# Routing each batch row inside the attention segment ahead of a mixture-of-experts stage, and scattering its rows into expert pages there

## Chip, cores and metric

One core of a Trainium2 chip (trn2) runs the whole program as one launch. The metric is the device time of one execution in microseconds (us); lower is better.

## What is computed

A decoder of four layers on x of shape 4 x 512 x 128 in float32 (four batch rows of 512 tokens, 128 features). Each layer is attention, cross attention and a feed-forward part, each followed by a residual sum and a layer norm. The feed-forward parts of the last three layers are mixtures of experts, and they are what the change is about:

```python
# layer 1: 8 experts, 1 chosen;  layer 2: 16 experts, 2 chosen;
# layer 3: 31 experts, 3 chosen, and one shared expert
probs = softmax(x @ Wr + br)
vals, idx = top_k(probs, K)
y = sum over the K chosen e of  vals[e] * (act(x @ W1[e] + b1[e]) @ W2[e] + b2[e])
x = layernorm(x + y)              # layer 3 adds the shared expert as well
```

The hidden width is 512 in layers 1 and 2 (ReLU) and 128 in layer 3 (GELU). The attention has 16 heads of 8 features.

## The kernel before

The program is a row of blocks, each ended by a barrier of all engines: a setup block, then `segment` 1 (all attention of layers 0 and 1), `routed_experts` 1, `segment` 2, `routed_experts` 2, `group_attention`, `segment` 3 (one narrow cross attention for each batch row) and `routed_experts` 3. "Stage" below means a `routed_experts` block.

A `segment` runs four chains of jobs, one for each batch row u. A planner (`Plan`) puts every step on a due time, plays the engines through with estimated durations, and so writes the order of instructions of each engine; each engine then goes through its own list strictly in order. Batch rows end one after another; the last step of each is `back_evac` (L1461), a ScalarE copy of the normalised, transposed row to `xT`.

A stage is written by hand. Its head does all routing of the 2048 tokens at once: logits on TensorE (L1902, L1905), softmax and top-k on VectorE over 16 tiles of 128 tokens (L2062 to L2098), the rank of each token within its expert by matmuls with a triangular matrix (L1917 to L1924), the first page of each expert (L2112 to L2131), and the place of each token in a DRAM buffer `sorted` made of pages of 128 rows, one expert to a page (L2133 to L2140). GpSimd then scatters the 128-token tiles by one indirect DMA each (L2249): 16 in stage 1, 32 in stage 2, 48 in stage 3. A row carries 128 features, the gate and the token's id. The gates are turned (L1930) and multiplied with the second biases (L1945), and VectorE adds that to x (L2182); TensorE goes no further until this is done for all four rows.

Then comes the loop over NT pages: 23, 47 and 78. For page i, in each engine's own order:
- SyncE loads the weights of the page's expert into one of 5 slots (514 KB a page in stages 1 and 2, 128.5 KB in stage 3, L1882), as soon as page i-5 is through its second matmul.
- ScalarE first issues the load of the rows of page i+5 into one of 7 slots `x_in` (`rows_in`, L2020), then copies the turned rows of page i+1 out of PSUM (L2026), then does its half of the activations of page i (L2040).
- TensorE turns page i+2 (L1955), does the first matmuls of page i+1 (L1965), then the second ones of page i (L1980).
- VectorE does its half of the activations of page i (stages 1 and 2, L2205), then `finished(i-1)`: the target row index by two small bit operations (L2191, L2196) into `y_slot`, with the gate multiplied onto the result between them (L2193); then it counts `y_ready` up (L2198).
- GpSimd waits for `y_ready` and scatters the result into `by_token` by an indirect DMA (L2254), whose landing counts one of 5 `y_sent` up.

The wait of `rows_in` is what keeps a slot from being overwritten too early:

```python
def rows_in(n):
    since(act, t_full, n - X_SLOTS + 1)
    since(act, y_ready, n - X_SLOTS + 1)     # page n-7 multiplied
    act.dma_start(x_in[:, n % X_SLOTS], sorted_x[n * P:(n + 1) * P, :])...
for i in range(NT):
    rows_in(i + X_SLOTS - 2)                 # n = i + 5, so page i-2
```

After the loop the results are read back by token, summed and normalised.

Of the kernel before, what the change touches and what calls it, by code (L numbers as in the profile page):

```python
# [7 lines left out]
F32 = mybir.dt.float32  # L8
# [23 lines left out]
LP = LH * LD  # L32

# [13 lines left out]
    + [("iota", 80), ("ids", B * QT), ("lane", 1), ("dump1", 1), ("dump2", 1), ("dump3", 1)]  # L47
# [98 lines left out]
OPENS = ("q", "k", "v", "rq", "rk", "rows", "gather", "turn", "out", "back", "hidden")  # L146
# [31 lines left out]
class Plan:  # L178


    def __init__(self, chains, turns):
        self.at = []
        self.jobs = []
# [10 lines left out]
        while any(self.chains):  # L194
            for u, chain in enumerate(self.chains):
                while chain and chain[0].kind != "att":
                    self.light(chain.pop(0))
# [11 lines left out]
    def light(self, job):  # L209
# [24 lines left out]
        elif job.kind == "mlp":  # L234
# [5 lines left out]
            self.finish(job, t + 14.5)  # L240

# [109 lines left out]
    def needs(self, item):  # L351
# [82 lines left out]
        if task == "post_c":  # L434
            return [("root", x, 1)]
        if task == "back":
# [14 lines left out]
    def engines(self, item):  # L451
# [16 lines left out]
        if task in ("q_split", "root"):  # L468
            return ("POOL",)
        if task in ("k_evac", "v_evac", "o_copy", "turn_evac", "back_evac", "gelu"):  # L470
            return ("ACT",)
        if task in ("q_evac", "rq_evac", "rk_evac", "split", "share", "mix", "quant_a", "quant_b", "quant_c", "post_a", "post_b",
                    "post_c"):
# [10 lines left out]
    def closes(self, item):  # L484

        task, x = item[0:2]
        closed = {"o_copy": "values", "share": "gather", "mix": "local", "post_a": "out", "gelu": "hidden"}.get(
# [46 lines left out]
    def length(self, engine, item):  # L534
# [10 lines left out]
        if engine == "DVE":  # L545
# [3 lines left out]
                    "quant_b": 3.6, "quant_c": 4.0, "post_c": 1.4, "k_split": 2.2 if task != "k_split" or x.att.wide else 1.0}[task]  # L549
        if engine == "ACT":  # L550
            short = {"k_evac": 0.33, "v_evac": 0.26} if task in ("k_evac", "v_evac") and not x.att.wide else {}
            return short.get(task, 2.0 if task == "gelu" else 0.6)
        if engine == "POOL":
            return 2.8 if task == "root" else 1.3 if task == "k_split" and not x.att.wide else 3.8
        return 0.0

    def passes(self, item):
# [25 lines left out]
        if task == "values":  # L583
# [4 lines left out]
                         "turn": 0.6, "back": 0.6, "local": 2.3, "hidden": 0.9,  # L588
# [131 lines left out]
def build(nc, io):  # L720
    ctx = ExitStack()
    with ctx:
# [28 lines left out]
        y_slot = sb("y_slot", [P, 5, 1], I32)  # L751
# [40 lines left out]
        pick = sb("pick", [P, QT, 32])  # L792
        gates = sb("gates", [P, B, QT, 32])
        r1 = sb("r1", [P, QT])
        e_b2 = sb("e_b2", [32, 3, D])

# [21 lines left out]
        sorted_rows = [nc.dram_tensor(f"sorted{li}", ((B * QT * top + n_exp - 1) * P, D + 2), F32, kind="Internal").ap()  # L818
# [3 lines left out]
        def clear_sorted_rows():  # L822
# [9 lines left out]
            assert n == CLEARS  # L832

# [168 lines left out]

        bias_kept = [False] * K_SLOTS

        def segment(plan, weights, meanwhile=None, rest_needed=False):
# [35 lines left out]
            q_roped_no, k_roped_no = numbered("DVE", "rq_evac"), numbered("DVE", "rk_evac")  # L1041
# [1640 lines left out]
```

## Time and profile before

| | us |
|---|---|
| median of 3 runs | 2512.96 (2501.08 to 2529.7) |
| profiled execution, its own time | 2522.71 |
| its span, first to last instruction | 2520.9 |
| mean granted TensorE clock (share of full) | 0.87 |

Lines of the trace give start and duration in us, the engine (PE and PEld are TensorE's matmuls and weight loads, DVE VectorE, ACT ScalarE, POOL GpSimd, SP SyncE; ACTq and SPq are DMA issues in those queues), the source line, tiles written and read, and in brackets how long the engine stood idle before it and what ended that.

### The profile page before, as it was taken

The page shows a single profiled execution, that of the slowest core. Times are in us where ns is not written, and L with a number is a line of the kernel's source. Part 1 is how long each engine was busy: PE and PEld are TensorE (multiplying, and loading weights), DVE is VectorE, ACT ScalarE, POOL GpSimd, SP SyncE. Part 2 cuts the span into 40 slices and gives each one's busy share as a digit, 9 for nine tenths or more (in the row PEclk, how much of TensorE's full clock was granted, in tenths as well). Part 3 has the DMA queues.
Part 4 walks back from the last instruction along what each step waited for, and adds up shares of the span by engine and source line. Part 5 has one row for each costly group of instructions (what it writes and reads, how often), then busy time and mean ns, then how long its engine had stood idle before and what let it go on. Part 6 is the DMA issues. An engine that isn't in the chain of part 4 may idle for free. (4 is left out here: it accounts for less than half of the span.)

```text
span 2520.9 us, 44062 instructions
## 1 busy us (share of the span) xinstructions
PE 2059.6 (82%) x15299; PEld 1045.7 (41%) x15318; DVE 1479.7 (59%) x3239; ACT 1162.7 (46%) x2245; POOL 590.5 (23%) x879
## 2 busy tenths in 40 slices
PE   4799999997799999577999999886495997895372
PEld 1233355543333334373554444443492344333252
DVE  5778766657887854256665646444256766437134
ACT  1477766562177765131565566742142442252041
POOL 4111112113411101233021111111540000202673
PEclk8799999999899999686998989887697999896586
DMA  4400011010101100161010100101591000100275
GB/s 146 188 27 27 27 40 38 22 29 1 51 27 32 28 15 16 48 228 51 27 39 22 28 21 11 37 16 50 171 339 38 1 1 1 45 17 17 66 215 150
DMA packets 135672, 148.30 MB, mean 59 GB/s; under 512 B 30033, under 2 KB 120593, under 8 KB 134174
## 3 DMA queue, kind: packets, MB, share of 16 engines
q1 hardware_dynamic: 97374, 100.77, 13.5%
q10 hardware_dynamic: 30272, 28.61, 3.5%
q0 software_dynamic: 7808, 16.10, 1.8%
q8 instruction: 125, 2.05, 0.3%
q14 instruction: 93, 0.76, 0.1%
HBM read 72.43 MB, written 26.99 MB: 39 GB/s over the span
## 5 line engine op out<-in xcount | busy, mean ns | idle before, releaser
L1413 ACT ACTIVATE probs<-psE 128x512 f32<-128x512 f32 (+2 forms) x1248 | 699.6, 584 | 410.6 <-PE psE L1150 189.5
L1550 DVE TENSOR_REDUCE maxima<-psM 128x2 f32<-128x1024 f32 (+4 forms) x640 | 677.7, 1081 | 350.7 <-PE psM L1220 137.6
L1243 PE MATMUL psE<-q_stack,k_stack 53*128 53x512 bf16 (+3 forms) x1152 | 372.8, 361 | 46.1 <-ACT probs L1413 35.5
L1220 PE MATMUL psM<-k_stack,q_stack 51*128 51x512 bf16 (+3 forms) x1280 | 351.6, 350 | 10.1 <-DVE maxima L1550 7.5
L1243 PEld LDWEIGHTS psE<-q_stack,k_stack 53*128 53x128 bf16 x1152 | 98.2, 94 | 244.4 <-ACT probs L1413 156.0
L1698 POOL TENSOR_SCALAR pool_t<-mean_var 128x4 f32<-128x4 f32 x60 | 15.0, 251 | 670.2 <-DVE mean_var L1475 666.5
L1220 PEld LDWEIGHTS psM<-k_stack,q_stack 51*128 51x128 bf16 x1280 | 102.6, 98 | 165.2 <-issue 89.7
L2254 POOL DMA_INDIRECT by_token<-probs,y_slot x148 | 141.8, 958 | 118.2 <-DVEq L2198 99.3
L2026 ACT COPY probs<-psE 128x128 f32<-128x128 f32 x148 | 39.4, 266 | 267.3 <-PE psE L1955 173.5
L1150 PE MATMUL psM<-masks_bf,ident_bf 64*128 64x128 bf16 (+2 forms) x832 | 156.4, 271 | 5.1 <-DMA k_stack<-k_parts 4.9
L1150 PE MATMUL psE<-masks_bf,ident_bf 64*128 64x128 bf16 (+2 forms) x960 | 156.9, 249 | 0.0
L1263 PE MATMUL psB<-probs,values 128*32 128x256 f32 (+3 forms) x1728 | 155.2, 431 | 1.4 <-ACT probs L1413 0.9
L1263 PE MATMUL psA<-probs,values 128*32 128x256 f32 (+3 forms) x1600 | 150.0, 447 | 2.8 <-ACT probs L1413 1.7
L995 POOL CAST k_parts<-work 128x512 bf16<-128x512 f32 (+2 forms) x29 | 12.6, 434 | 404.3 <-issue 237.3
L1150 PEld LDWEIGHTS psE<-masks_bf,ident_bf 64*128 64x128 bf16 x960 | 94.3, 98 | 28.7 <-issue 4.1
L1243 PE MATMUL psE<-q_stack,kc_stack 53*77 53x512 bf16 x256 | 96.8, 434 | 10.4 <-ACT probs L1413 9.3
L995 POOL CAST q_parts<-work 128x512 bf16<-128x512 f32 x36 | 22.1, 614 | 348.1 <-DVE work L1504 208.4
L1965 PE MATMUL psM<-probs,values 128*128 128x128 f32 x476 | 83.6, 300 | 24.6 <-issue 17.6
L1150 PEld LDWEIGHTS psM<-masks_bf,ident_bf 64*128 64x128 bf16 x832 | 81.1, 101 | 29.0 <-issue 15.6
L1965 PEld LDWEIGHTS psM<-probs,values 128*128 128x128 f32 x476 | 66.8, 202 | 39.5 <-issue 22.0
L2249 POOL DMA_INDIRECT sorted<-probs,slot_i x48 | 55.2, 1150 | 99.6 <-DVEq L2142 85.9
L1273 PE MATMUL psB<-masks_bf,ident_bf 128*128 128x512 bf16 x245 | 66.6, 428 | 12.6 <-DVE ot L1583 8.6
(477 smaller groups left out, 3610.0 us busy)
## 6 DMA issues: line engine op xcount, KB each, us to landing
q_stack<-q_parts SPq DMA_DIRECT2D x432, 64.0 KB
values<-experts_dram SPq DMA_DIRECT2D x40, 514.0 KB, 4.8
values<-experts_dram SPq DMA_DIRECT2D x79, 128.5 KB, 2.0
k_stack<-k_parts SPq DMA_DIRECT2D x156, 64.0 KB
hid<-experts_dram SPq DMA_DIRECT2D x15, 514.0 KB, 4.8
work<-experts_dram SPq DMA_DIRECT2D x15, 514.0 KB, 4.9
sorted<-hid ACTq DMA_DIRECT2D x7, 1024.0 KB, 10.7
c_values<-sorted ACTq DMA_DIRECT2D x78, 65.0 KB
```

Source lines behind the costliest of these rows:

```text
L995: me.mark(engine.tensor_copy(out[:, 0, 0:n], src[:, 0:n]))
L1150: last = nc.tensor.matmul(view, ident_bf[lo:lo + 64, side, 0:view.shape[0]], both[lo:lo + 64, side, at:at + wide].unsqueeze(1) .to_broadca ...
L1220: out, len(heads), keys, lo, max_mask(c, t), lambda i, to, start, stop: nc.tensor.matmul(to, q_stack[lo:lo + R_MAX, job.a % Q_SLOTS, pair_ ...
L1243: lambda h, to, start, stop: nc.tensor.matmul(to, ks[lo:lo + R_END, pairs[h], k * P:k * P + c.kn], q_stack[lo:lo + R_END, job.a % Q_SLOTS, ...
L1263: last = nc.tensor.matmul(x_bank[b][32 * j:32 * j + 32, q0:q1], vs[:, k, 2 * pair + hb, :], probs[:, (e.key0 + k) % 2, j, q0:q1], start=k ...
L1273: nc.tensor.matmul(x_bank[b][:, :], ident_bf[:, 0, :], masks_bf[:, 0, 0:S], start=True, stop=True)
L1413: nc.scalar.activation(probs[0:c.kn, m % 2, heads[0]:heads[-1] + 1, q0:S], psE[0:c.kn, n % 2, 0:len(heads) * (S - q0)].rearrange("p (h q) ...
L1550: nc.vector.tensor_reduce(top, psM[:, at:at + len(banks), 0:per * keys].rearrange("p b (h k) -> p b h k", h=per), AX_X, ALU.max, negate=Tr ...
L1965: last = nc.tensor.matmul(psM[:, 2 * (i % 2) + f // 2, f % 2 * P:(f % 2 + 1) * P], w[:, f * P:(f + 1) * P], x_turned[:, i % 2], start=True ...
L2026: nc.scalar.copy(x_turned[:, i % 2], psE[:, i % 2, 0:P]).then_inc(t_taken, 1)
L2249: nc.gpsimd.indirect_dma_start(sorted_x, bass.IndirectOffsetOnAxis(ap=slot_i[:, j, g:g + 1], axis=0), rows_of[j][:, g, :], None).then_inc( ...
L2254: nc.gpsimd.indirect_dma_start(by_token, bass.IndirectOffsetOnAxis(ap=y_slot[:, i % Y_SLOTS, :], axis=0), y_out[:, i % Y_SLOTS], None).the ...
```

## The change

Routing becomes a job of each batch row, `Job("route", u)`, at the end of its chain in the segment ahead of the stage; a class `Routing` holds its state. Its steps join the planner's lists: `stage` (GpSimd copies the row's features into the staging rows), `logits`, `pick_a`, `soft`, `pick_b`, `ranks`, `slots`, and for the first three batch rows `scatter`. The fourth row's scatters (4, 8 and 12 of them) open the stage. Experts get their pages batch row by batch row, so a page table is extended as rows come (`before`, `tiles`, `open_row`, `owner`).

The staging rows have two places in stages 1 and 3 and one in stage 2; `slot_free` makes a later batch row wait, on VectorE and on GpSimd, until all scatters of all earlier rows have landed.

Free places in the pages now hold spill ids: a DMA of single 4-byte words writes them once early in segment 1 (`spill_sorted_rows`, 128 words for each of the 148 pages). So the target index of a result row is read straight from its slot in `x_in`: the two bit operations are gone from `finished`, the result's scatter takes its indices from `x_in`, and `rows_in` waits for that scatter's landing. In stages 1 and 2 turning the gates and the bias sums stay at the head, where they now follow the barrier at once; in stage 3 they and the shared expert move into the loop after pages 4, 12, 20, 28.

```diff
+            def slot_free(self, eng, u):
+                if u >= len(self.rows_at):
+                    eng.wait_ge(self.placed, 16 * QT * self.top * u)
...
+    def route(self, job):
...
+        for j in range(self.top):
+            self.put(t - 1.0 + j, "stage", job, j)
+        self.put(t, "logits", job)
+        self.put(t + 1.5, "pick_a", job)
+        self.put(t + 2.3, "soft", job)
+        self.put(t + 2.8, "pick_b", job)
+        self.put(t + 6.0, "ranks", job)
+        self.put(t + 7.0, "slots", job)
+        if len(self.routes) < B:
+            for i in range(self.top * QT):
+                self.put(t + 12.0 + 1.1 * i, "scatter", job, i)
...
+            def pick(self, me, u):
...
+                self.slot_free(me.eng, u)
...
+                        elif task == "pick_b":
+                            dve.wait_ge(route_exped, routed_no["soft"][job])
+                            routing.pick(me, job.u)
+                            dve.sem_inc(route_picked, 1)
+                        elif task == "slots":
+                            src, free = wait_full(dve, job, "ranks")
+                            routing.place(me, job.u, src, free)
+                            dve.sem_inc(route_placed, 1)
+                            routing.list_pages(me, job is plan.routes[-1])
+                            routing.keep_gates(me, job.u)
...
+                        elif task == "stage":
+                            j = item[2]
+                            pool.wait_ge(turn_ready, turned_no[plan.before[job]])
+                            if j == 0:
+                                routing.slot_free(pool, job.u)
+                            me.mark(nc.gpsimd.tensor_copy(routing.row_tile(job.u, j)[:, :, 0:D], xt[:, job.u]))
...
+        def spill_sorted_rows():
+            nc.scalar.wait_ge(cleared, 16 * CLEARS)
+            nc.scalar.wait_ge(ids_made, len(spills))
+            for rows_of_stage, ids in zip(sorted_rows, spills):
+                to = rows_of_stage.rearrange("(p r) w -> p r w", p=P).bitcast(I32)
+                nc.scalar.dma_start(to[:, :, D + 1:D + 2], ids.unsqueeze(2), ...).then_inc(cleared, 16)
...
                     def rows_in(n):
-                        since(act, t_full, n - X_SLOTS + 1)
-                        since(act, y_ready, n - X_SLOTS + 1)
+                        if n >= X_SLOTS:
+                            wait_loaded(act, y_sent, n - X_SLOTS)
...
                     def finished(i):
                         dve.wait_ge(down, i + 1)
                         if i >= Y_SLOTS:
                             wait_loaded(dve, y_sent, i - Y_SLOTS)
-                        me.mark(nc.vector.tensor_tensor(to, x_row.bitcast(I32)[:, D + 1:D + 2], keep_i[:, i:i + 1],
-                                                        ALU.bitwise_and))
-                        nc.vector.tensor_scalar(y_out[:, i % Y_SLOTS], (psA, psB)[i % 2][:, 0:D], x_row[:, D:D + 1],
-                                                None, ALU.mult)
-                        me.wait()
-                        me.mark(nc.vector.tensor_tensor(to, to, dump_i[:, i:i + 1], ALU.bitwise_or))
-                        me.wait()
-                        dve.sem_inc(y_ready, 1)
+                        nc.vector.tensor_scalar(y_out[:, i % Y_SLOTS], (psA, psB)[i % 2][:, 0:D],
+                                                x_in[:, i % X_SLOTS, D:D + 1], None, ALU.mult).then_inc(y_ready, 1)
...
                 def _(pool):
-                    pool.wait_ge(copied, top)
-                    for j in range(top):
-                        pool.wait_ge(placeable, j + 1)
-                        for g in range(G):
-                            nc.gpsimd.indirect_dma_start(...)
+                    for i in range(QT * top):
+                        routing.scatter(B - 1, i)
                     for i in range(NT):
                         pool.wait_ge(y_ready, i + 1)
                         nc.gpsimd.indirect_dma_start(
-                            by_token, bass.IndirectOffsetOnAxis(ap=y_slot[:, i % Y_SLOTS, :], axis=0),
+                            by_token, bass.IndirectOffsetOnAxis(ap=x_in[:, i % X_SLOTS, D + 1:D + 2].bitcast(I32), axis=0),
                             y_out[:, i % Y_SLOTS], None).then_inc(y_sent[i % Y_SLOTS], 16)
```

## Rows read from the trace of the kernel before

**Rows 1.** Loops, heads: us; busy PE, PEld, DVE, ACT, POOL; clock; DMA share; GB/s.
```profile
1071.00:1123.00 52.00, 47.42 (x391) 46.71 (x391) 25.22 (x115) 18.96 (x69) 21.95 (x23) 0.92 0.76 257
1801.00:1897.00 96.00, 91.83 (x799) 90.89 (x799) 51.54 (x235) 38.13 (x141) 45.05 (x47) 0.97 0.89 303
2386.00:2490.00 104.00, 72.42 (x390) 56.58 (x390) 38.36 (x234) 42.76 (x156) 74.77 (x78) 0.84 0.70 194
1031.70:1071.00 39.30, 17.80 (x113) 15.52 (x113) 12.90 (x48) 4.56 (x7) 15.59 (x16) 0.54 0.22 73
1733.00:1801.00 68.00, 18.56 (x113) 16.31 (x113) 23.80 (x61) 6.42 (x7) 31.13 (x32) 0.54 0.27 94
2279.00:2386.00 107.00, 35.82 (x153) 25.44 (x153) 50.50 (x75) 11.84 (x13) 54.48 (x48) 0.56 0.12 37
```

**Rows 2.** Timeline of the loop of stage 1, one page from its `rows_in` on.
```profile
1085.33 0.33 ACTq L2020 DMA_DIRECT2D work<-sorted  x1
...
1085.92 0.63 ACT L2040 ACTIVATE probs<-psM,hid 128x128 f32<-128x128 f32 x2
...
1087.40 1.06 PE L1980 MATMUL psB<-hid,probs 128*128 128x128 f32 x8
...
1088.49 0.16 DVE L2191 TENSOR_TENSOR y_slot<-work,hres 128x1 int32<-128x1 int32 x1 [0.28 <-PE psB L1980]
1088.57 0.34 DVE L2193 TENSOR_SCALAR probs<-psB,work 128x128 f32<-128x128 f32 x1
...
1089.12 0.33 ACTq L2020 DMA_DIRECT2D work<-sorted  x1
...
1089.31 0.95 POOL L2254 DMA_INDIRECT by_token<-probs,y_slot  x1 [0.94 <-DVEq L2198]
```

**Rows 3.** Timeline of the loop of stage 1, at its beginning.
```profile
1073.23 1.92 PE L1965 MATMUL psM<-probs,hid 128*128 128x128 f32 x8
```

**Rows 4.** Scatters of `by_token`: two first ones, seven last ones of stage 1.
```profile
L2254 POOL DMA_INDIRECT by_token<-probs,y_slot x2: 953/954/956, 1079.6 to 1081.7; - x2
...
DMA to landing us min/median/max: 4.3/4.3/4.3
L2254 POOL DMA_INDIRECT by_token<-probs,y_slot x7: 953/956/959, 1110.2 to 1121.5; - x7
...
DMA to landing us min/median/max: 2.2/2.8/5.5
```

**Rows 5.** Timeline of the loop of stage 3: `rows_in` of two pages apart.
```profile
2394.99 0.33 ACTq L2020 DMA_DIRECT2D c_values<-sorted  x1
...
2397.15 0.33 ACTq L2020 DMA_DIRECT2D c_values<-sorted  x1
```

**Rows 6.** Scatters of `by_token` in stage 3 and who waited for them.
```profile
L2254 POOL DMA_INDIRECT by_token<-probs,y_slot x78: 954/959/968, 2390.4 to 2487.8; - x78
...
  DVE y_slot L2191: 20.5, 25
```

**Rows 7.** Timeline of the head of stage 1: VectorE, gates turned, last bias sum.
```profile
1040.00 0.29 DVE L2076 TENSOR_REDUCE probs<-probs 128x16 f32<-128x128 f32 x1
...
1043.36 3.57 PE L1930 MATMUL psM<-pack,gates 128*8 128x128 f32 x16
...
1055.97 0.69 DVE L2182 SCALAR_TENSOR_TENSOR yt<-xt,psE 128x512 f32<-128x512 f32 x1 [1.02 <-PE psE L1945]
```

**Rows 8.** Last copies of batch rows: two of segment 2, two of segment 3.
```profile
1676.28 0.59 ACT L1461 COPY xT<-psB 128x512 f32<-128x512 f32 x1
...
1732.34 0.59 ACT L1461 COPY xT<-psB 128x512 f32<-128x512 f32 x1 [11.48 <-PE psB L957]
...
2239.07 0.58 ACT L1461 COPY xT<-psB 128x512 f32<-128x512 f32 x1
...
2278.29 0.59 ACT L1461 COPY xT<-psB 128x512 f32<-128x512 f32 x1 [8.69 <-PE psB L957]
```

**Rows 9.** DMA queues: packets, MB, share of 16 engines' span.
```profile
q1 hardware_dynamic: 97374, 100.77, 13.5%
```

More of the change, by code:

```diff
@@ L143, in __init__ @@
         self.exp_time = 2.9 if not self.wide else {None: 11.3, "causal": 9.5, "tril2": 8.5}[masks]
-OPENS = ("q", "k", "v", "rq", "rk", "rows", "gather", "turn", "out", "back", "hidden")
+OPENS = ("q", "k", "v", "rq", "rk", "rows", "gather", "turn", "out", "back", "hidden", "logits", "ranks")
 def pair_and_half(c, g, j):
@@ L435, in needs @@
             return [("root", x, 1)]
+        if task in ("logits", "pick_a", "stage"):
+            old = self.routes[:self.routes.index(job)][-1:]
+        if task == "logits":
+            return [("back_evac", before)]
+        if task == "pick_a":
+            return [("logits", x)] + [("slots", j) for j in old]
+        if task == "soft":
+            return [("pick_a", x)]
+        if task == "pick_b":
+            return [("soft", x)]
+        if task == "ranks":
+            return [("pick_b", x)]
+        if task == "slots":
+            return [("ranks", x)]
+        if task == "stage":
+            return [("post_b", before)] + [("scatter", j, self.top * QT - 1) for j in old]
+        if task == "scatter":
+            return [("slots", x), ("stage", x, self.top - 1)]
         if task == "back":
@@ L486, in closes @@
         task, x = item[0:2]
-        closed = {"o_copy": "values", "share": "gather", "mix": "local", "post_a": "out", "gelu": "hidden"}.get(
+        closed = {"o_copy": "values", "share": "gather", "mix": "local", "post_a": "out", "gelu": "hidden",
+                  "pick_a": "logits", "slots": "ranks"}.get(
             task, task[:-5] if task.endswith("_evac") else None)
@@ L1372, in _ @@
                                 tokens_out(pe, out, xT[:, job.u], w, bias).then_inc(full, 1)
+                        elif task == "logits":
+                            n, u = routing.n, job.u
+                            wait_freed(pe, plan.before[job], "back")
+                            out, full = bank_x(job, "logits")
+                            nc.tensor.matmul(out[:, 0:QT * n].rearrange("p (t e) -> p t e", e=n), ones[0:3, :],
+                                             row(f"br{routing.li}").unsqueeze(1).to_broadcast([3, QT, n]), start=True,
+                                             stop=False)
+                            for t in range(QT):
+                                tokens = xT_tiles[:, t, u] if routing.late else xT[:, u, t * P:(t + 1) * P]
+                                last = nc.tensor.matmul(out[:, t * n:(t + 1) * n], tokens, col(f"wr{routing.li}"),
+                                                        start=False, stop=t == QT - 1)
+                            last.then_inc(full, 1)
+                        elif task == "ranks":
+                            pe.wait_ge(route_picked, routed_no["pick_b"][job])
+                            out, full = bank_x(job, "ranks")
+                            routing.rank_picks(out, job.u).then_inc(full, 1)
                         elif task == "back":
@@ L1662, in _ @@
                         if task == "q_split":
+                            if later is not None and job.a == 2:
+                                number_spills(pool)
                             if job.att.rope:
@@ L1809, in routed_experts @@
                 x_in = words(flat_c, 0, X_SLOTS, RW)
[L1810 to L1812 removed]
+                gatesT = work[0:32]
             else:
```

595 lines of the change are left out of this document (340 added, 255 removed).

## Prediction

> **What bounds the kernel now.** I read the busy time by stretch first, then the timeline inside the loops, then the scatters' landing times, because the change touches two kinds of places: the heads of the three expert stages and their page loops. The heads take 39.3, 68.0 and 107.0 us, and in them no engine is busy for more than about half [rows 1]: each is one chain from the last batch row's copy over logits, VectorE's routing and GpSimd's scatters to the first page. The loops take 52, 96 and 104 us [rows 1].
>
> What bounds the loops is the point on which all hangs. In stage 1, ScalarE issues `rows_in` at 1085.33, its activations of that page start at 1085.92, TensorE's second matmuls at 1087.40, VectorE's `finished` at 1088.49, and the `rows_in` two pages on starts at 1089.12, right behind the `y_ready` of this page [rows 2]. So the chain closes on itself every two pages: 1089.12 - 1085.33 = 3.79 us, or 1.895 a page, and TensorE, busy 47.4 of 52 us [rows 1], is full at the same pace. In stage 3 the same chain takes 2397.15 - 2394.99 = 2.16 us for two pages [rows 5], 1.08 a page; there GpSimd's scatters set the pace, 78 of them from 2390.4 to 2487.8, or (2487.8 - 2390.4)/77 = 1.27 us [rows 6]. ScalarE is in order: whatever `rows_in` waits for, the copy and the activations behind it wait for too, and TensorE and VectorE for those.
>
> **Part 1, the wait of rows_in (loops, slower).** The change keeps the place and the page of this wait and puts the landing of the page's scatter in place of `y_ready`. Since the wait for the earlier event already closes the chain in the trace, a wait for a later event of the same page must lengthen it. The new chain for two pages:
>
> - From `rows_in` to VectorE's `finished`: 1088.49 - 1085.33 = 3.16 us [rows 2]. In it TensorE still queues behind its own previous page; with slack that falls away, some 0.3 us by my estimate (bounds 0 and 0.5).
> - The gate multiply, 0.34 us, which today lies between the two bit operations [rows 2]. They go, and of the 0.63 us from `finished` to the next `rows_in` that is all that stays.
> - From its end to the scatter's start: today 1089.31 - 1088.91 = 0.40 us [rows 2], the second bit operation in it; I take 0.3 (bounds 0 and 0.4).
> - The landing L, counted from the scatter's start. The trace has 2.2 us at the least and 5.5 at the most at the end of stage 1, where the weight loads run out, and 4.3 for its first two scatters, where a weight load was issued just ahead of each [rows 4]. In the new loop each scatter again comes just behind a load of 514 KB, which is released by the same second matmuls, but no further one follows for a whole page. I take 4.0 for stages 1 and 2.
>
> Sum: 3.16 - 0.3 + 0.34 + 0.3 + 4.0 = 7.5 us for two pages, 3.75 a page, +1.85 over 70 pages = +130 us. With L between 2.2 and 4.6 it is 2.85 to 4.05 a page, +67 to +151 us.
>
> Then the clock. Eight matmuls take 1.06 us in the running loop and 1.92 at its beginning [rows 2, 3], the two levels of 2.4 and 1.2 GHz. At 3.75 us a page TensorE is busy for 60%, between the heads (45% at most, granted 0.54) and the loop of stage 3 (70%, granted 0.84) [rows 1]. Two groups of eight lie in the chain; always at the low level they would cost 2 x 0.86 = 1.7 us for two pages, +60 us over 70. I take a quarter, +15 us.
>
> Stage 3: 2.16 - 0.63 + 0.34 + 0.3 = 2.2 us, plus L. Its weight loads are a quarter as large, so I put L a quarter of the way from 2.2 to 4.3, at 2.75 (bounds 2.2 and 4.6; that landings are late here today shows in VectorE's 25 waits, 20.5 us, for the scatter five pages back [rows 6]). (2.2 + 2.75)/2 = 2.48 a page, +1.21 over 78 pages = +94 us (+72 to +166). The four gate turns, shared matmuls and bias sums that come into this loop each delay one page by a copy of about 0.6 us and matmuls of 1 to 2 us, of which the new slack hides most: +6 us.
>
> Loops together: 130 + 15 + 94 + 6 = +245 us.
>
> A rule that speaks to the size of L: the Trainium skill, "DMA: Bandwidth & Descriptors", section "Anatomy of one DMA", gives a GpSimd-issued DMA about 2.0 us of fixed cost plus its bytes over 436 GB/s, whatever else runs. By it a 64 KB scatter lands in 2.15 us. The trace agrees only where loads are absent (2.2 at the least) and not beside them (4.3) [rows 4]. By the rule the loops would grow by about 67 + 72 = 139 us and not by 245; that is the second rival.
>
> **Part 2, the heads (shorter).** Stage 1: the fourth batch row's own routing stays behind its last copy. It is some 45 short VectorE operations one after another; today's on 128 x 128 take 0.29 us [rows 7], these are a quarter as large, say 0.2, with logits, exp and ranks 12 us in all. After the barrier come gates and bias sums, today from 1043.36 to 1056.66 = 13.3 us [rows 7], beside 4 scatters and the first loads (4 x 1.27 + 2.3 + 2.5 = 10 us), which they hide. 12 + 1 + 13.3 = 26 instead of 39.3: -13 us.
>
> Stages 2 and 3 gain less, since `slot_free` makes the batch rows take turns. In stage 2, with one staging place, a row's picks wait for the landing of the row before: about 5 us of picks, 1 of ranks, 6 of slots, 8 x 1.27 = 10.1 of scatters, 2.3 of landing, 25 us a row. Rows end from 1676.28 to 1732.34 [rows 8]; the first turn ends near 1702, the next near 1728 and 1753, so the fourth row picks at 1753, not at 1733, has its slots at 1766, and the first page turns at about 1783 instead of 1801: -18 us (bounds 0 and -38, the latter with no turn waiting).
>
> In stage 3 a row takes 8 of picks, 1 of ranks, 8 of slots, 12 x 1.27 = 15.2 of scatters and 2.3 of landing, 34 us, and rows end only 13 us apart, from 2239.07 to 2278.29 [rows 8]. The first two scatter by about 2298; the third picks then and has landed at 2333; the fourth picks at 2333, is through at 2354, and its 12 scatters, landing and row loads last to 2373 instead of 2386: -13 us (bounds +10 and -67).
>
> Heads: -44 us.
>
> **Part 3, inside the segments.** Three quarters of the routing moves in front of the barrier: VectorE's blocks delay the maxima of other rows, GpSimd's staging copies and scatters delay the `root` step that ends every row, and a VectorE blocked in `slot_free` holds up all behind it, but mostly the row that must wait for its turn anyway. The spill words are 128 x 148 = 18944 single-word packets in ScalarE's queue; at queue 1's mean of 13.5% x 16 x 2521 / 97374 = 0.056 us a packet [rows 9] they hold 16 engines for 66 us in all, early in segment 1, beside the moves of queries and keys. Bounds 0 and +40 for both; I take +10.
>
> **Sum.** The profiled execution took 2522.7 us, span 2520.9; it lies 0.4% above the median of 2512.96. 2522.7 + 245 - 44 + 10 = 2734; against the median, 10 us less: about 2725 us, 8% slower.
>
> **The rivals.** (a) The landing wait is off the path, and what is left is the heads: 2522.7 - 44 + 6 + 10 = 2495, or 2485 against the median, over 1% faster. It decides at L = 3.79 - 3.5 = 0.3 us in stages 1 and 2 and at 2 x 1.27 - 2.2 = 0.3 in stage 3; for it, VectorE's own wait for `y_sent` five pages back costs little [rows 6]; against it, that is five pages and not two, and no scatter landed in under 2.2 us [rows 4]. 4%. (b) L is 2.2 everywhere, the clock stays high and the heads give 60 to 80: 2522.7 + 139 - 70 + 10 - 10 = 2590. For it, the slower loops thin out the loads (257 GB/s in stage 1 today [rows 1]); against it, the two first scatters at 4.3 [rows 4]. 13%. (c) L is 4.6 in all stages and TensorE stays at the low level: stages 1 and 2 take (3.5 + 1.7 + 4.6)/2 = 4.9 a page, +210; stage 3 with 0.4 more (2.2 + 0.4 + 4.6)/2 = 3.6, +182; heads -30: about 2880. 8%. (d) The routing isn't hidden: waiting VectorE and GpSimd stall the attention, and the heads' gain is lost in the segments: 2725 + 54 = 2780. 10%.
>
> **How the numbers follow.** The forecast has 65%, rivals (a) to (d) 4, 13, 8 and 10. The range goes from just above (b), 2600, to between (d) and (c), 2830; it leaves out some 2 in 10. 1% is 25 us, about what a measurement of this kernel can tell from no change. Faster by over 1%: 3%, most of (a); within it: 3%, the rest of (a) with a little of (b) where the heads give all of their 118; slower: 94%.
>
> **What the new profile would show.** Right: ScalarE's copy L2026 (its new number) idle until a DMA of `by_token`; the scatters 3.4 to 4.2 us apart in stages 1 and 2 and 2.2 to 2.9 in stage 3; TensorE's granted clock lower in the loops; three quarters of the scatters of `sorted` ahead of the barriers, in bursts parted by landings in stages 2 and 3; gates and bias sums at the barrier in stage 1. Wrong: loops at 1.9 and 1.27 a page (part 1 falls, rival a), or landings near 2.2 beside the weight loads (rival b), or the segments longer by more than 40 us (rival d).

## The result, and the profile after

The changed kernel takes 2756.16 us (median of 4 runs, 2754.88 to 2762.92) against 2518.7 us for the kernel before (4 runs): a ratio of 1.0955, 95% interval 1.0885 to 1.1026. It is 9.5% slower. The profiled execution took 2755.51 us with a span of 2753.7, 232.8 us more than the span of before.

Where that lies, both profiled spans cut at the same events: a segment ends with the start of the last batch row's copy into `xT`, a head with the first page turn, a loop runs from the first to the last scatter of `by_token`:

| us | before | after | difference |
|---|---|---|---|
| segment 1, head 1, loop 1 | 1031.2, 39.8, 41.9 | 1065.4, 24.9, 72.5 | +34.2, -14.9, +30.6 |
| segment 2, head 2, loop 2 | 610.8, 69.1, 87.3 | 641.4, 36.1, 163.2 | +30.6, -33.0, +75.9 |
| group attention with segment 3, head 3, loop 3 | 382.6, 108.0, 97.4 | 427.9, 62.0, 209.2 | +45.3, -46.0, +111.8 |

The loops grew by 218 us, the heads shrank by 94 and the segments grew by 110; what lies between the first turns and the first scatters, and the tail, makes -2.

The three loops as windows, first of the kernel before, then of the changed kernel (columns as in [rows 1]: us; busy PE, PEld, DVE, ACT, POOL with counts; clock; DMA share; GB/s):

```profile
1079.60:1121.50 41.90, 40.33 (x359) 39.88 (x357) 23.51 (x108) 16.91 (x62) 21.02 (x23) 1.00 0.85 286
1808.40:1895.70 87.30, 85.82 (x764) 85.13 (x763) 49.83 (x228) 36.08 (x134) 44.05 (x46) 1.00 0.94 320
2390.40:2487.80 97.40, 68.58 (x377) 53.51 (x375) 37.87 (x231) 41.23 (x151) 73.81 (x78) 0.87 0.72 200
```

```profile
1096.60:1169.10 72.50, 48.05 (x358) 44.88 (x357) 20.51 (x64) 16.74 (x62) 20.93 (x23) 0.93 0.54 165
1853.50:2016.70 163.20, 102.64 (x766) 95.69 (x765) 43.56 (x136) 35.96 (x134) 44.03 (x46) 0.94 0.55 171
2511.20:2720.40 209.20, 119.67 (x466) 94.65 (x465) 29.75 (x81) 47.26 (x159) 73.68 (x78) 0.56 0.34 93
```

TensorE's count of matmuls in loops 1 and 2 is what it was, but it is now busy for 63 to 66% of the time, and the DMA engines for 54 to 55%: nothing in these rows is full, so engines wait for each other in turn. The waits of ScalarE name it (engine, tile and line, what ended the wait: us in total, times, longest):

```profile
ACT probs L2323 <- DMA by_token<-probs,work: 162.8, 51, 6.3
ACT probs L2323 <- DMA by_token<-probs,c_values: 126.3, 44, 4.5
```

L2323 is the copy behind `rows_in`. It stands still for 289 us in 95 waits, until a scatter has landed. One closed turn of that in loop 1, from the timeline:

```profile
1128.68 0.95 POOL L2431 DMA_INDIRECT by_token<-probs,work  x1 [3.48 <-DVE probs L2375]
...
1132.14 0.33 ACTq L2317 DMA_DIRECT2D work<-sorted  x1
1132.57 0.27 ACT L2323 COPY probs<-psE 128x128 f32<-128x128 f32 x1 [3.73 <-DMA by_token<-probs,work]
1132.73 0.63 ACT L2343 ACTIVATE probs<-psM,hid 128x128 f32<-128x128 f32 x2
...
1133.90 1.06 PE L2279 MATMUL psA<-hid,probs 128*128 128x128 f32 x8
...
1134.99 0.35 DVE L2375 TENSOR_SCALAR probs<-psA,work 128x128 f32<-128x128 f32 x1 [0.28 <-PE psA L2279]
...
1135.62 0.95 POOL L2431 DMA_INDIRECT by_token<-probs,work  x1 [3.57 <-DVE probs L2375]
```

A scatter at 1128.68, 3.46 us until `rows_in` may go, 3.48 us from there to the scatter two pages on: 6.94 us for two pages, where the loop before needed 3.79 [rows 2].

The first seven loads of a loop find free slots, so only 16, 40 and 71 pages of the three loops wait for a landing. These are the scatters at which that ends; from the first scatter of each loop (1096.6, 1853.5 and 2511.2) to them a page takes 3.73, 3.80 and 2.80 us, and the pages after them take 2.1, 1.9 and 1.8:

```profile
1156.24 0.95 POOL L2431 DMA_INDIRECT by_token<-probs,work  x1 [1.83 <-DVE probs L2375]
...
2005.51 0.96 POOL L2431 DMA_INDIRECT by_token<-probs,work  x1 [5.76 <-DVE probs L2375]
...
2709.66 0.96 POOL L2431 DMA_INDIRECT by_token<-probs,c_values  x1 [0.32 <-issue]
```

The same turn in loop 3:

```profile
2633.40 0.96 POOL L2431 DMA_INDIRECT by_token<-probs,c_values  x1 [3.45 <-DVE probs L2375]
2634.68 0.96 POOL L2431 DMA_INDIRECT by_token<-probs,c_values  x1 [0.32 <-issue]
...
2636.37 0.33 ACTq L2317 DMA_DIRECT2D c_values<-sorted  x1
...
2636.93 0.33 ACTq L2317 DMA_DIRECT2D c_values<-sorted  x1
...
2638.39 0.35 DVE L2375 TENSOR_SCALAR probs<-psA,c_values 128x128 f32<-128x128 f32 x1 [4.20 <-PE psA L2279]
2639.02 0.95 POOL L2431 DMA_INDIRECT by_token<-probs,c_values  x1 [3.38 <-DVE probs L2375]
```

Here 2.97 + 2.65 = 5.62 us for two pages, against 2.16 for the chain before [rows 5]. The scatters go in pairs here, 1.28 us apart in this one: its second scatter has its `rows_in` after 2.25 us. And the landings of all scatters, one pair of lines for each loop (duration of the issue in ns, first and last start; below, us from issue to landing):

```profile
L2431 POOL DMA_INDIRECT by_token<-probs,work x23: 952/952/958, 1096.6 to 1169.1; - x23
...
DMA to landing us min/median/max: 2.2/3.4/4.9
...
L2431 POOL DMA_INDIRECT by_token<-probs,work x47: 957/957/966, 1853.5 to 2016.7; - x47
...
DMA to landing us min/median/max: 2.2/3.5/4.8
...
L2431 POOL DMA_INDIRECT by_token<-probs,c_values x78: 952/957/963, 2511.2 to 2720.4; - x78
...
DMA to landing us min/median/max: 2.2/2.3/3.0
```

Four places in the timeline show what routing does to the engines that it borrows: ScalarE issuing the spill words in segment 1, VectorE waiting in `slot_free` in segments 2 and 3, and the same for the fourth row of stage 3, in head 3:

```profile
228.89 7.56 ACTq L897 DMA_DIRECT2D sorted<-rprobs  x1
236.55 0.60 ACT L1722 ACTIVATE probs<-psE 128x512 f32<-128x512 f32 x1 [9.34 <-issue]
...
1746.23 0.22 DVE L1144 TENSOR_REDUCE routing<-logits 128x4 f32<-128x64 f32 x1 [9.41 <-DMA sorted<-staged,slot_i]
...
2434.09 0.28 DVE L1144 TENSOR_REDUCE k_stack<-k_stack 128x4 f32<-128x124 f32 x1 [12.10 <-DMA sorted<-values,slot_i]
...
2467.91 0.28 DVE L1144 TENSOR_REDUCE k_stack<-k_stack 128x4 f32<-128x124 f32 x1 [13.22 <-DMA sorted<-k_stack,slot_i]
```

The heads lost scatters, and VectorE's routing with them. In head 3 of the kernel before, 48 scatters, 1.27 us apart, ran until 4 us before the first turn; in the changed kernel 24 are left, since the third row's choice also falls behind the last copy (2444.56). First the last 16 of before, then the 24 of after:

```profile
L2249 POOL DMA_INDIRECT sorted<-k_stack,slot_i x16: 955/959/962, 2363.0 to 2381.9; - x16
```

```profile
L1126 POOL DMA_INDIRECT sorted<-k_stack,slot_i x12: 954/958/980, 2451.6 to 2465.5; - x12
L1126 POOL DMA_INDIRECT sorted<-values,slot_i x12: 954/958/979, 2488.5 to 2502.4; - x12
```

In heads 1 and 2, 12 and 24 scatters fewer are 15.2 and 30.5 us at that pace, and the heads are 14.9 and 33.0 us shorter. In head 3, 24 fewer are 30.5 of the 46.0 us. VectorE was busy for 50.5 us in that head before and for 24.2 us after; that the rest of the gain comes from there is argued, not shown.

### The profile page after: what moved, and what is told of

Read it like the earlier page. It is cut to its first block and busy times, and to the rows that moved or that the text cites. A ratio compares the mean times of both kernels' runs of the same rounds, so it can differ in the third digit from the quotient of the medians.

```text
span 2753.7 us, 44712 instructions
## 1 busy us (share of the span) xinstructions
PE 2184.4 (79%) x15597; PEld 1101.0 (40%) x15597; DVE 1516.4 (55%) x3461; ACT 1151.5 (42%) x2246; POOL 598.1 (22%) x906
## 3 DMA queue, kind: packets, MB, share of 16 engines
q8 instruction: 127, 2.08, 0.3%
## 5 line engine op out<-in xcount | busy, mean ns | idle before, releaser
L1536 PE MATMUL psE<-q_stack,k_stack 53*128 53x512 bf16 (+3 forms) x1152 | 378.6, 365 | 52.2 <-ACT probs L1722 41.5
L1513 PE MATMUL psM<-k_stack,q_stack 51*128 51x512 bf16 (+3 forms) x1280 | 357.7, 354 | 12.1 <-DVE maxima L1865 8.0
L2264 PE MATMUL psM<-probs,values 128*128 128x128 f32 x476 | 101.8, 347 | 137.0 <-issue 137.0
L2323 ACT COPY probs<-psE 128x128 f32<-128x128 f32 x148 | 39.2, 265 | 403.9 <-DMA by_token<-probs,work 162.8
L2264 PEld LDWEIGHTS psM<-probs,values 128*128 128x128 f32 x476 | 82.7, 243 | 157.9 <-issue 157.4
L2051 POOL TENSOR_SCALAR pool_t<-mean_var 128x4 f32<-128x4 f32 x60 | 14.9, 248 | 569.0 <-DVE mean_var L1789 565.1
L1566 PE MATMUL psA<-masks_bf,ident_bf 128*128 128x512 bf16 x417 | 109.5, 420 | 10.3 <-DVE yt L1932 4.2
L2431 POOL DMA_INDIRECT by_token<-probs,work x70 | 66.9, 956 | 197.3 <-DVE probs L2375 196.7
L2431 POOL DMA_INDIRECT by_token<-probs,c_values x78 | 74.6, 957 | 143.4 <-DVE probs L2375 134.4
L2375 DVE TENSOR_SCALAR probs<-psA,c_values 128x128 f32<-128x128 f32 x39 | 13.7, 351 | 145.7 <-PE psA L2279 145.7
```

What stands on the lines that cost most here:

```text
L1513: out, len(heads), keys, lo, max_mask(c, t), lambda i, to, start, stop: nc.tensor.matmul(to, q_stack[lo:lo + R_MAX, job.a % Q_SLOTS, pair_ ...
L1536: lambda h, to, start, stop: nc.tensor.matmul(to, ks[lo:lo + R_END, pairs[h], k * P:k * P + c.kn], q_stack[lo:lo + R_END, job.a % Q_SLOTS, ...
L1566: nc.tensor.matmul(x_bank[b][:, :], ident_bf[:, 0, :], masks_bf[:, 0, 0:S], start=True, stop=True)
L2264: last = nc.tensor.matmul(psM[:, 2 * (i % 2) + f // 2, f % 2 * P:(f % 2 + 1) * P], w[:, f * P:(f + 1) * P], x_turned[:, i % 2], start=True ...
L2323: nc.scalar.copy(x_turned[:, i % 2], psE[:, i % 2, 0:P]).then_inc(t_taken, 1)
L2431: nc.gpsimd.indirect_dma_start(by_token, bass.IndirectOffsetOnAxis(ap=x_in[:, i % X_SLOTS, D + 1:D + 2].bitcast(I32), axis=0), y_out[:, i ...
```

## The experiments

The theory: the loops pay for the landing in a chain of two pages, and the heads' gain is lost in the segments, because routing takes VectorE's time there, and waits in `slot_free`, on the path of the attention. The rivals: the loops pay for something else (indices out of the page rows, gates in the loop, the transfers themselves), and the segments lose by order, clock or the spill words. Times are medians; where there is no interval, it was one execution. Ratios are to the kernel before.

**e1: the wait alone, in the kernel before.**

```diff
-                        since(act, y_ready, n - X_SLOTS + 1)
+                        if n >= X_SLOTS:
+                            wait_loaded(act, y_sent, n - X_SLOTS)
```

> One part alone, put into the kernel before: the load of page n waits for the landing of the result scatter of page n-7 in place of the readiness of its rows; bit operations, index ring, heads and segments stay as before. Recurrence theory (a chain of two pages closed by a landing sets the page time): the three loops grow by what they grew in the changed kernel, +31, +76 and +112 us, so about 2518.7 + 218 = 2737 us (2715 to 2760, since the two bit operations stay on the chain), with ScalarE's copy idle until a DMA of by_token. Rival (the loops grew for other reasons: indices read out of the page rows, gates and bias in the loop, other transfers): loops stay at 42, 87 and 97 us and the time at about 2520 us.

Measured: 2734.55 us, ratio 1.0859 (1.0809 to 1.0910). The loops take 70.1, 151.9 and 215.8 us, +211 in all, while segments and heads are those of the kernel before. The waits of its ScalarE:

```profile
ACT probs L2027 <- DMA by_token<-probs,y_slot: 304.1, 87, 6.9
```

That alone makes loops close to those of the changed kernel. Indices from the page rows and gates in the loop had no part in this run, so that rival is out.

**e2: the wait undone, in the changed kernel.**

```diff
+                        me.mark(nc.vector.tensor_copy(y_slot[:, i % Y_SLOTS, :],
+                                                      x_in[:, i % X_SLOTS, D + 1:D + 2].bitcast(I32)))
...
-                        if n >= X_SLOTS:
-                            wait_loaded(act, y_sent, n - X_SLOTS)
+                        since(act, y_ready, n - X_SLOTS + 1)
```

> The same part undone in the changed kernel: VectorE copies the page's row numbers into a ring of five tiles, the result scatter takes them from there, and the load of page n waits for readiness of page n-7 as in the kernel before. Recurrence theory: loops back to about 42, 87 and 98 us, 2756 - 218 = 2538 us (2525 to 2555); heads and segments as in the changed kernel, so slightly slower than before by the 16 us that they lose together. Rival (other reasons in the loop): 2740 to 2760 us. Rival (heads pay in full and segments lose nothing once loops are short): 2480 us.

Measured: 2549.6 us, ratio 1.014 (1.0073 to 1.0207). Its loops, as windows:

```profile
1086.90:1128.10 41.20, 40.16 (x357) 39.71 (x356) 21.86 (x86) 16.86 (x62) 21.05 (x22) 1.00 0.86 291
1813.50:1900.00 86.50, 85.42 (x766) 85.21 (x764) 46.40 (x182) 35.98 (x134) 44.08 (x47) 1.00 0.94 322
2394.90:2503.20 108.30, 86.86 (x466) 67.07 (x465) 34.42 (x158) 45.45 (x159) 73.72 (x78) 0.86 0.64 180
```

Loops 1 and 2 are back to 41 and 87 us with TensorE full. Loop 3 keeps 10.9 us over the kernel before: the four gate turns, shared matmuls and bias sums in it, since the 8th, 16th, 24th and 32nd gap between its scatters are 3.8 to 4.2 us long and the others some 1.27. With the loops repaired the kernel is still 1.4% slower than before: that loop, and heads and segments together, lose.

**e3, e4: the lead of the page loads, four and three in place of five.**

```diff
-                    for n in range(X_SLOTS - 2):
+                    for n in range(X_SLOTS - 3):
...
-                        if i + X_SLOTS - 2 < NT:
-                            rows_in(i + X_SLOTS - 2)
+                        if i + X_SLOTS - 3 < NT:
+                            rows_in(i + X_SLOTS - 3)
```

For a lead of three, `X_SLOTS - 4` in the same places.

> One size: pages are loaded four ahead in place of five with the same seven slots, so that the wait is for the landing of the page three back. Recurrence theory: the same chain (6.6, 7.1 and 5.4 us) is shared by three pages, 2.2, 2.37 and 1.81 us a page in the three loops, 24, 54 and 70 us less, about 2608 us (2590 to 2640). Rival (landings or transfers are slow by themselves and each page pays its own): page times stay at 3.3, 3.55 and 2.72 us and the time at 2756 us.

> Pages loaded three ahead, the wait is for the landing of the page four back. Recurrence theory: a quarter of the chain is 1.65, 1.77 and 1.36 us, under the old page time of 1.90 in stages 1 and 2 and a little over 1.27 in stage 3, so loops of about 42, 88 and 105 us and 2546 us (2535 to 2575). Rival (each page pays its own landing): 2756 us. Rival (three pages ahead are too few to cover a load's 2 to 3 us): the copy waits for page loads instead, and the time stays over 2600 us.

Measured: 2631.89 us with four, 2598.99 with three. With four, the pages that wait take 2.56, 2.60 and 1.93 us each in the three loops; times three that is a chain of 7.7, 7.8 and 5.8 us, against 7.5, 7.6 and 5.6 for two pages in the changed kernel (3.73, 3.80 and 2.80, doubled). So the chain is shared by the pages in flight, as the theory has it; per-page prices would have left the page time alone. The forecast for this run had divided whole loops, with the pages that wait for nothing in them, and so had the chain too short. Part of the chain moved: the landings come later again, with 4.3 us in the mean from a scatter to its `rows_in` in loop 1 where it was 3.7, and the other half of the chain is shorter, 3.5 for 3.9. Of the landings themselves the trace tells 5 of 23:

```profile
L2431 POOL DMA_INDIRECT by_token<-probs,work x23: 956/960/961, 1090.9 to 1144.8; - x23
...
DMA to landing us min/median/max: 2.2/4.4/4.6
```

With three the theory missed: 50.5, 110.0 and 127.6 us in the loops and not 42, 88 and 105. Something else ends last, near the last rival of that expectation, which had the time over 2600 us and the wait at the copy; it is TensorE that waits, as in loop 2 (the first line; the one below it is the stretch's own start):

```profile
PEld psE L2254 <- DMA work<-sorted: 19.2, 21, 2.9
PEld psE L2254 <- issue: 9.6, 1, 9.6
```

The page turn waits for its page (19.2 us of such waits, where loop 2 took 22 us more than the theory's 88). The page loads of that loop land 4.1 us after their issue in the median, 6.7 at the most (2.7 and 3.7 in the changed kernel's loop), and three pages no longer cover that.

**e5: the spill words from SP's queue.** The base of this and the next three is e2, the kernel with the index ring.

```diff
-                            if later is not None and e.n == 8:
-                                later()
...
+                            if later is not None and job.a == 4 and item[2] == 2 * NB - 1:
+                                later()
...
-            nc.scalar.wait_ge(ids_made, len(spills))
+            nc.sync.wait_ge(ids_made, len(spills))
```

> The kernel of e2 with the three word DMAs of the spilled ids issued from SP's queue in place of ScalarE's, behind the query moves of the fifth attention. Theory (the issue of these DMAs holds ScalarE, 9.3 us idle before its next exponential, and the attention with it): segment 1 some 10 us shorter, 2549.6 - 10 = 2540 us (2530 to 2545). Rival (SP's moves of queries and keys queue behind the 10 us of issue and the attention loses the same there): 2545 to 2560 us. Rival (the words cost by their traffic, not by their issue): 2550 us.

Measured: 2558.52 us, ratio 1.0175 (1.0122 to 1.0227): no gain, as the two rivals had it; with runs from 2543 to 2569 us, the one with SP's moves (2545 to 2560) and the one with the traffic (2550) can't be told apart. Segment 1 took 1070.0 us here, and 1070.8 in e8; the five profiled runs with the words in ScalarE's queue have 1054.8 to 1065.4, 1060.7 in the mean. Moves of queries and keys lie behind the words in SP's queue; that these moves lose more there than ScalarE's 9.3 us is argued, not shown.

**e6: a semaphore for each staging place.** Row u then waits for the scatters of row u-2 alone, in stages 1 and 3.

```diff
-                if u >= len(self.rows_at):
-                    eng.wait_ge(self.placed, 16 * QT * self.top * u)
+                n = len(self.rows_at)
+                if u >= n:
+                    eng.wait_ge(self.placed[u % n], 16 * QT * self.top * (u // n))
...
-                    self.row_tile(u, j)[:, t, :], None).then_inc(self.placed, 16)
+                    self.row_tile(u, j)[:, t, :], None).then_inc(self.placed[u % len(self.rows_at)], 16)
```

> The kernel of e2 with a semaphore of its own for each of the two staging places of stages 1 and 3, so that row u waits for the scatters of row u-2 alone; stage 2 keeps its one place. Theory W (the waits for all earlier scatters stop VectorE, 12 us inside segment 3 and 13.2 us in the head of stage 3): both go, 2549.6 - 25 = 2525 us (2518 to 2535). Rival D (inside the segment what costs is VectorE's own routing instructions, and the wait there is covered by other engines): only the 13 us of the head go, 2537 us (2532 to 2545). Rival (GpSimd, which issues a scatter each 1.26 us, sets the pace of the last rows anyway): no change, 2550 us.

Measured: 2525.04 us, ratio 1.0076 (1.0045 to 1.0108). Against the kernel with the index ring alone, segment 3 went from 429.0 to 415.3 us and head 3 from 61.5 to 52.7: 22.5 of the 25 us, so the wait inside the segment was on the path too.

**e7: VectorE's choice of experts issued four times.**

```diff
-                            routing.pick(me, job.u)
+                            for _ in range(4):
+                                routing.pick(me, job.u)
```

> The kernel of e2 with the choice of the experts of a row (the block of VectorE instructions from the sum of the exponentials to the picked sum) issued four times in a row; the result of each repetition is the same. One block takes 2.1 us in segment 1, 7.6 us in segment 3 and some 4.3 us in segment 2 by its count of instructions, so three more are 6.3, 12.9 and 22.8 us a row. Theory D (in the segments VectorE's routing time lies on the path of the attention): all four rows pay, 4 x 42 = 168 us, about 2715 us (2690 to 2730). Rival W (VectorE has time to spare beside the attention, and the segments lose by waits and by order): only the last row pays, 42 us, 2592 us (2580 to 2615).

Measured: 2696.68 us, +147 against e2. One repetition in segment 1 takes 2.03 to 2.08 us, as its first instruction shows, four times in the timeline:

```profile
1019.14 0.15 DVE L1145 TENSOR_REDUCE routing<-logits 128x4 f32<-128x32 f32 x1
...
1021.17 0.19 DVE L1145 TENSOR_REDUCE routing<-logits 128x4 f32<-128x32 f32 x1
...
1023.25 0.19 DVE L1145 TENSOR_REDUCE routing<-logits 128x4 f32<-128x32 f32 x1
...
1025.32 0.18 DVE L1145 TENSOR_REDUCE routing<-logits 128x4 f32<-128x32 f32 x1
```

Three rows pay inside each segment. Segment 1 is 20 us longer than the mean of the runs with the same segment (19 were put in), segment 2 28 us (36 put in, at 3.9 us a block), segment 3 65 us (68 put in). The heads grew by 6, 8 and 21. Of some 122 us put into the segments 113 came back: VectorE time added to the routing lengthens a segment nearly one to one, theory D holds, and the rival with spare time is out. A longer choice also delays the next row's turn in `slot_free`, so the run doesn't part VectorE's time from the turns; but in segment 3 the gaps between copies without such a wait grew too, from 34 and 28 to 55 and 50 us.

**e8: both edits together.** e2 with the diffs of e5 and e6.

> The kernel of e2 with the edits of e5 and e6 together, as a version that may beat both. By the theories the parts add: 2549.6 - 10 - 25 = 2515 us, level with the kernel before (2516 us). By rival D inside segment 3 it is 2527 us, by the rivals that find no gain in either edit 2550 us.

Measured: 2537.69 us, ratio 1.0122 (1.0082 to 1.0163). The two parts add, but with the sign that the run of the spill words alone had: 13 us slower than e6.

**e9: routing in segment 3 only.** Stages 1 and 2 and their segments are those of the kernel before, segment 3 and stage 3 those with index ring and own semaphores; only stage 3 needs spill ids, and they are written in head 1.

```diff
-            Job("att", u, L1c, "std", xt[:, u]),
-            Job("route", u),
-        ] for u in range(B)], [0, 1, 2, 3] * 5, K1), linear, to1, ...
-        routed_experts(to1, "experts1")
+            Job("att", u, L1c, "std", xt[:, u]),
+        ] for u in range(B)], [0, 1, 2, 3] * 5, 0), linear, None, ...
+        routed_at_head(1, E1, K1, "experts1")
```

> One part alone, as a version that may beat both: stages 1 and 2, with their segments, as in the kernel before (whole routing at the stage's head); segment 3 and stage 3 as in e6 (routing in the segment, own semaphore for each staging place, index ring, gates and bias in the loop); the word DMA of stage 3's spilled ids is issued in the head of stage 1. Theory (routing on VectorE lengthens each segment by what it takes there, the head gives back what its scatters took): segments 1 and 2 back to 1031 and 600 us, heads 1 and 2 back to 40 and 69 us; against the kernel before only segment 3 (+33), head 3 (-55) and loop 3 (+9) differ, -13 us, 2507 - 13 = 2494 us (2485 to 2503), ratio 0.995. Rival (segments 1 and 2 were longer for their order of work or the clock, not for the routing): they stay at 1060 and 650 us and the heads come back, 2525 + 49 = 2574 us.

Measured: 2501.36 us against 2508.48, ratio 0.9972 (0.9949 to 0.9995): the one version that beats both, by 0.3%, at the edge of what can be told from nothing. Segments 1 and 2 take 1040.2 and 592.4 us and heads 1 and 2 42.3 and 66.8: with the routing out of them (the instructions of all its engines, and the spill words) the segments are back where the kernel before has them. Segment 3, head 3 and loop 3 take 419.0, 52.3 and 105.9 us.

**e10: the words of stages 2 and 3 in the tail of stage 1.** The base is e6.

```diff
+                    if li == 1:
+                        spill_sorted_rows(slice(1, 3))
                     for u in range(0 if shared else B):
                         act.wait_ge(x_full, u + 1)
```

> The kernel of e6 with the word DMAs of the spilled ids of stages 2 and 3 moved from ScalarE's middle of segment 1 to its idle time behind the loop of stage 1; only stage 1's 23 words a partition stay where they were. Theory (the 9.3 us in which ScalarE issued them were lost to the attention): segment 1 some 8 us shorter, 1061 to 1053 us, and 2525 - 8 = 2517 us (2510 to 2522). Rival (the attention makes these up later in the segment): 2525 us. Rival (the words' traffic is what costs, and in the tail it meets the loads of the results): 2530 us.

Measured: 2520.91 us, ratio 1.0057 (1.0035 to 1.0079). Segment 1 took 1053.8 us, 7 under the mean of the five runs with all words in it, 1 under the least of them. The direction is that of the theory, but the intervals of the two kernels overlap: what the words cost in segment 1 isn't settled beyond some 0 to 9 us.

## Why the prediction came out as it did

The forecast, 2725 us, was 31 us short of 2756, and it was the likeliest case that came: slower, by the two-page chain. But it was near partly because two errors offset each other.

- **Part 1, the chain: right in kind.** Put in alone it makes +211 us; taken out it gives back 207. From `rows_in` to the scatter two pages on I had 3.16 - 0.3 + 0.34 + 0.3 = 3.5 us in stages 1 and 2; the turn shown above has 3.48.
- **Stages 1 and 2: the page time was right, the count of pages was not.** Forecast were 3.75 us a page over 70 pages, measured 3.73 and 3.80 over the 56 that wait; the others went on at about 1.9 to 2.1. So these loops grew by 106.5 us in place of 130 + 15, and the 14 pages too many are some 26 us of that. L was a little over-sized: assumed 4.0, measured 3.7 in the mean of the pages that wait. The medians of 3.4 and 3.5 above are lower since they count the loop's last scatters, which land in 2.2 to 2.3 us when no weight load is left. The clock cost about what was set for it. From `rows_in` to the scatter two pages on takes 3.48 us in 38 of the 56 turns and 3.9 to 5.6 in the other 18, those with slower matmuls; that is some 12 us in all, by my estimate. The clock was at 0.80 in the first 25 us of loop 1 and at its higher level (2.4 GHz) after:

```profile
1096.60:1122.00 25.40, 16.69 (x101) 15.82 (x101) 5.76 (x18) 4.75 (x18) 5.69 (x6) 0.80 0.52 157
1122.00:1156.00 34.00, 20.88 (x169) 18.76 (x167) 9.60 (x30) 7.13 (x27) 9.53 (x10) 1.00 0.61 191
```

- **The rule for L.** The rule of the Trainium skill ("DMA: Bandwidth & Descriptors", section "Anatomy of one DMA") gives an estimate of 2.15 us for a 64 KB scatter. The trace agrees in loop 3, 2.3 in the median beside small loads, and not in loops 1 and 2, 3.7 in the pages that wait. That it holds whatever else runs was my reading of it, and here it doesn't.
- **Stage 3: L over-sized, the rest of the chain under-sized.** The scatters go in pairs, 1.27 us apart, GpSimd's pace, with 3.7 to 4.4 us between pairs. The first of a pair lands after 2.3 to 3.0 us, the second after 2.2 to 2.3; the mean is 2.44 where I had 2.75. From `rows_in` to the scatter two pages on took 3.16 us in the mean and 2.65 in the turn shown, where I had 2.2. TensorE's clock was near its lower level there (1.2 GHz; 0.56 in the window above, with TensorE busy for 57%; 0.86 in e2). The forecast had a term for the clock in stages 1 and 2 and none for stage 3, where only rival (c) had 0.4 us for it. Loop 3 grew by 111.8 us in place of 94 + 6, over 71 pages that wait and not 78. The in-loop gates, 10.9 us in e2, had been taken at 6.
- **Part 2, the heads: -44 forecast, -94 measured.** I let the rows take turns in the head: in stage 3 the fourth row was to pick at 2333 and its pages to turn at 2373. The turns were taken, but mostly in the segment. There the last copy itself comes late: the copies of segment 3's four rows stand 34, 28 and 26 us apart, from 2356.85 to 2444.56, and stood 13 apart [rows 8]. In e6, where no row waits inside the segment, they stand 34, 28 and 13 apart; so the wait makes the last gap, and that VectorE's routing work makes the other two is argued. The head behind them looks short for that.
- **Part 3, the segments: +10 forecast, +110 measured.** This is the step that failed. It said that a VectorE blocked in `slot_free` holds up "mostly the row that must wait for its turn anyway", and it gave no price to VectorE's routing instructions at all. The mechanism was that of rival (d), the routing isn't hidden. Over the profiled runs, segments with routing take 1060.7, 649.6 and 427.3 us in the mean and those without 1037.0, 597.5 and 381.1: +24, +52 and +46. VectorE's busy time in the three segments rose by 19, 35 and 41 us (709.4 to 728.7, 329.4 to 364.1, 218.4 to 259.3); with the waits of 9.4 and 12.1 us that is 19, 44 and 53, which agrees with the growth in sum and not segment by segment. That added VectorE time comes back in the segment is shown by e7, and that segments 1 and 2 return to their length without routing by e9; that the first copy of the routing costs its time by VectorE alone is argued. The other way that Part 3 named, GpSimd delaying `root`, isn't seen: VectorE's waits for `roots` fell from 5.9, 13.4 and 5.3 us in the three segments to 3.3, 9.7 and 0. What makes this dear is the cutting into rows: one instruction over all rows in head 1 took 0.29 us [rows 7], a quarter of it still takes 0.19:

```profile
1005.77 0.19 DVE L1152 TENSOR_REDUCE staged<-rprobs 128x4 f32<-128x32 f32 x1
```

- **The sum.** Loops 27 us too many, heads and segments 50 too few: -34 was forecast for these two, +16 came. That leaves 23 of the 31 us. The other 8 are mostly the 10 us taken off between the profiled execution and the median; the changed kernel's profiled execution lies at its median. So the forecast's nearness is partly luck. Rival (d) had put the loss of the heads' gain beside loops of +245, with +54 for it that its text doesn't work out (the heads' gain was -44); with loops of +218 it gives nearly the measured time. Rivals (a), (b) and (c) fell with the loops: a copy idle for 289 us, L at 3.7 and not 2.2 in stages 1 and 2, a clock that was up for most of them.

Of the signs named beforehand, the copy's wait for `by_token` came, and the spacing as written: 3.73 and 3.80 us in stages 1 and 2 where pages wait (3.30 and 3.55 in the mean of the whole loops) and 2.80 in stage 3. TensorE's clock was lower in the loops (1.00 before and 0.93 and 0.94 after, 0.87 before and 0.56 after), and three quarters of the scatters of `sorted`, 72 of 96, came ahead of the barriers. The sign against, segments longer by more than 40 us, came in segment 3 and for the three together.

## What to carry to other kernels

When a wait in an in-order queue is moved to a later event of the same item, count how many items lie between the wait and that event: the whole chain through the event, divided by that number, is the least time of an item (7.5 us over two pages here, 7.7 over three with the shorter lead). One small copy into a ring that frees the slot early was worth 207 us here. Before moving serial work under a busy stretch, ask whose time it takes there: VectorE was busy for 57 to 68% of these segments, and yet its added time came back nearly one to one; that this is because other engines wait for its results in turn is argued. Think twice before cutting work in small instructions into parts to move it, since a quarter of the data took two thirds of the time (0.19 us against 0.29). No run here moved it whole.

## What the runs showed of the hardware

- The landing of a 64 KB scatter came later where more was loaded around it: 4.7 us in the median in loop 1 of the kernel before at 286 GB/s, 3.4 in the changed one at 165 GB/s, 2.3 in its loop 3 at 93 GB/s. These are three points, and loop 3's loads are also a quarter as large.
- One DMA of 128 x 78 single words held its issuing queue for 7.56 us on ScalarE and 7.84 on SP; the three of them landed 6.5 to 27.9 us after their issue.
- The same segment code varied by up to 21 us between profiled runs (segment 2 without routing: 610.8, 589.3, 592.4), more than most of the edits to the segments were worth.
